# Multi-head cross attention: the last head chunk on halves by batch, its scores copied by ScalarE, and value projections reordered around chunk 0's turned scores

**Profiler page.** How to read it: one execution, slowest core, us unless ns; L and a number is a source line. 1 busy time by engine, 2 the same in 40 slices (tenths; PEclk the granted TensorE clock), 3 DMA queues, 4 the chain that set the end, 5 groups by cost and what they waited for, 6 DMA issues and landing times.

```text
span 44.8 us, 1388 instructions; the slowest of 8 cores (44.0 to 44.8 us)
## 1 busy us (share of the span) xinstructions
PE 40.2 (90%) x566; PEld 30.6 (68%) x566; DVE 27.8 (62%) x76; ACT 20.4 (46%) x39; POOL 18.4 (41%) x45
## 2 busy tenths in 40 slices
PE   0999899999999997999999999999998899999500
PEld 0999785666999985749888538433797776786300
DVE  1780614206972969898596999998995990000800
ACT  0730272085700004279008599994968885004000
POOL 3994006990049976000899708000069900000000
PEclk9999999999999999999999999999999999999999
DMA  0199999999999989899999995200000000000061
GB/s 0 16 253 272 130 284 297 293 303 284 287 301 343 362 307 352 284 343 339 343 322 276 231 214 179 106 24 0 0 0 0 0 15 0 0 0 0 0 233 60
DMA packets 3397, 7.89 MB, mean 176 GB/s; under 512 B 384, under 2 KB 1536, under 8 KB 3392
## 3 DMA queue, kind: packets, MB, share of 16 engines
q1 hardware_dynamic: 3168, 7.59, 57.5%
q10 hardware_dynamic: 224, 0.23, 1.7%
HBM read 7.49 MB, written 0.33 MB: 175 GB/s over the span
## 4 chain that ended last, share of the span: by engine, by line
PE 75%; DMA 9%; ACT 5%; DVE 2%; issue 2%; DVEq 1%
PE ps L332 13%; DMA xq<-in_xq 9%; PE ps L355 7%; PE ps L392 6%; PE ps L340 5%; PE ps L400 5%; PE ps L416 5%; PE ps L442 5%; PE ps L498 5%; PE ps L366 4%; PE ps L387 3%; PE ps L452 2%; PE ps L428 2%; ACT pT L690 2%; ACT pT L623 2%; PE ps L459 2%
## 5 line engine op out<-in xcount | busy, mean ns | idle before, releaser
L332 PE MATMUL ps<-xq,wq 128*128 128x256 f32 (+1 forms) x18 | 5.7, 458 | 0.1
L906 POOL TENSOR_TENSOR s<-s,m_g 128x616 f32<-128x616 f32 (+1 forms) x4 | 3.8, 992 | 3.9 <-ACT s L612 3.9
L504 PE MATMUL ps<-zeros 128*128 128x64 bf16 x76 | 4.2, 242 | 1.1 <-DVE zeros L760 1.1
L332 PEld LDWEIGHTS ps<-xq,wq 128*128 128x128 f32 (+1 forms) x18 | 3.5, 217 | 2.1 <-issue 1.5
L504 PEld LDWEIGHTS ps<-zeros 128*128 128x128 bf16 x76 | 4.1, 132 | 1.1 <-DVE zeros L760 1.1
L623 ACT ACTIVATE pT<-ps 128x1024 f32<-128x1024 f32 x4 | 3.9, 1017 | 0.5 <-PE ps L442 0.5
L752 DVE TENSOR_TENSOR res<-ps,xb 128x160 f32<-128x160 f32 (+1 forms) x3 | 1.0, 374 | 4.5 <-PE ps L498 4.5
L758 DVE COPY wkh<-wk 128x256 f32<-128x256 f32 x8 | 2.7, 391 | 1.6 <-DMA wk<-in_wk 1.5
L606 ACT ACTIVATE qs<-ps,half_of 128x256 f32<-128x256 f32 x6 | 2.4, 474 | 2.6 <-PE ps L332 2.6
L355 PE MATMUL ps<-cc,wkh 128*128 128x154 f32 (+1 forms) x24 | 3.5, 296 | 0.0
L355 PEld LDWEIGHTS ps<-cc,wkh 128*128 128x128 f32 (+1 forms) x24 | 3.2, 172 | 0.2
(11 more groups left out here) (104 smaller groups left out, 87.3 us busy)
## 6 DMA issues: line engine op xcount, KB each, us to landing
wks<-in_wks SPq DMA_DIRECT2D x2, 640.0 KB, 10.0
wv<-in_wv SPq DMA_DIRECT2D x2, 640.0 KB, 14.8
wvs<-in_wvs SPq DMA_DIRECT2D x2, 640.0 KB, 14.4
wk<-in_wk SPq DMA_DIRECT2D x4, 256.0 KB, 8.5
xq<-in_xq SPq DMA_DIRECT2D x2, 288.0 KB, 4.6
cc<-in_cc SPq DMA_DIRECT2D x1, 512.0 KB, 6.8
wo<-in_wo SPq DMA_DIRECT2D x2, 160.0 KB
xn<-in_xn SPq DMA_DIRECT2D x1, 320.0 KB, 14.7
```

What stands on the lines that cost most here:

```text
L332: mm = nc.tensor.matmul(turned_at(c), wq[rows, k, c * 128:(c + 1) * 128], xq[k][:, 0:T2], start=(k == 0), stop=(k == 1))
L504: nc.tensor.matmul(ps[:, 7, 0:WARM], zeros[:, :], zeros[:, 0:WARM], start=True, stop=True)
L906: nc.gpsimd.tensor_tensor(of_group(s_1[:, n - 2, :, :], g), of_group(s_1[:, n - 2, :, :], g), over_keys(m_g, n, g), ALU.add).then_inc(s_su ...
```

**Old kernel.**

- time, median of 3 runs: 48.39 us (46.77 to 52.47)
- profiled execution, its own time: 46.71 us
- its span on the slowest core: 44.8 us (cores 44.0 to 44.8)
- PE busy: 40.2 us, 90% of the span
- DVE busy: 27.8 us, 62%
- ACT busy: 20.4 us, 46%
- POOL busy: 18.4 us, 41%
- chain that ended last: PE 75%, DMA 9%, ACT 5%, DVE 2%, issue 2%

**Task.**

```python
# x (16,128,320), ctx (16,128,512), 20 heads of 16
q = heads(x @ to_q_w)
out = 0
for part, (k_w, v_w) in parts:        # text 77 keys, object 4, others 4, image 43
    k, v = heads(ctx[:, part] @ k_w), heads(ctx[:, part] @ v_w)
    p = softmax(q k^T / sqrt(16))     # over the keys of this part alone
    out += merge(p @ v)
out = out @ to_out_w + to_out_b + x
```

**Patch.** The last chunk (4 heads, 64 columns) is laid out so that rows 0 to 63 of a tile belong to batch item 0 and rows 64 to 127 to item 1. Before, its queries were projected twice (a copy of the 64 columns in each half), and the halves held text keys and image keys. Its query projections become two 64-column matmuls of 128 queries each in place of one 128-column matmul of 256; its keys are two matmuls per group and step; its scores are 8 matmuls over all 120 text and image keys in place of 16 over 77 or 43. The small keys' scores of this chunk become one matmul against a block tile whose other half is cleared. ScalarE copies the last chunk's scores from PSUM to `p_2`; VectorE takes the maxima from the copy, and GpSimd instead of VectorE subtracts them. The DMA of the image value weights comes ahead of those for the small values, and the matmuls of `values_b` are split in two, before and after chunk 0's turned scores, with the small value projection behind them. ScalarE takes the logarithm of the sums ahead of chunk 0's two exponentials, with the copy of the small values between these.

```diff
-        qs = [sb(f"qs{c}", [128, EB, S]) for c in range(NC)]
+        qs = [sb(f"qs{c}", [128, EB, S] if c < 2 else [128, 2, S]) for c in range(NC)]
...
         def scores_at(n):
-            return pair_of((0, 2, 6, 0, 6)[n])
+            return pair_of((0, 2, 0, 6)[n])
+
+        def last_scores_at(b):
+            return pair_of((0, 2)[b])
...
             sp.dma_start(wv[0][:, :, :], wv_d[0]).then_inc(w_v[0], 16)
+            sp.dma_start(wv[1][:, :, :], wv_d[1]).then_inc(w_v[1], 16)
             for g in range(2):
                 sp.dma_start(wvs[:, g, :, :], wvs_d[g]).then_inc(w_vs[g], 16)
-            sp.dma_start(wv[1][:, :, :], wv_d[1]).then_inc(w_v[1], 16)
...
             def project_queries(k, c):
                 rows = slice(0, XC[k])
-                mm = nc.tensor.matmul(turned_at(c), wq[rows, k, c * 128:(c + 1) * 128], xq[k][:, 0:T2],
-                                      start=(k == 0), stop=(k == 1))
+                if c == 2:
+                    for b in range(B):
+                        mm = nc.tensor.matmul(turned_at(2)[b * 64:b * 64 + XC[2], :], wq[rows, k, 256:C],
+                                              xq[k][:, b * S:(b + 1) * S], start=(k == 0), stop=(k == 1))
+                else:
+                    mm = nc.tensor.matmul(turned_at(c), wq[rows, k, c * 128:(c + 1) * 128], xq[k][:, 0:T2],
+                                          start=(k == 0), stop=(k == 1))
...
             def last_keys():
-                for k in range(KC):
-                    text_step(2, k)
-                    image_step(2, k)
+                for g, (first, n) in enumerate(GROUPS):
+                    for k in range(KC):
+                        for b in range(B):
+                            at = g * B * N_TXT + b * n
+                            mm = nc.tensor.matmul(keys_at(2)[b * 64:b * 64 + XC[2], first:first + n], k_weights(g, k, 2),
+                                                  cT[:, k, at:at + n], start=(k == 0), stop=(k == KC - 1))
+                mm.then_inc(k_done[2], 1)
...
+                mm = nc.tensor.matmul(small_at[:, 2 * BLOCK:3 * BLOCK], qu[2][:, :], k_small2[:, :, :].rearrange("p n h -> p (n h)"),
+                                      start=True, stop=True)
...
             def last_scores():
                 for e in range(2):
-                    for b in range(B):
-                        i = e * B + b
-                        for j in range(2):
-                            for at, g in ((scores_at(4), 0), (last_image_scores, 1)):
-                                rows, n = strip_of(g, j), GROUPS[g][1]
-                                mm = nc.tensor.matmul(at[:, j, i * S:i * S + n], qs[2][rows, i, :], kn[rows, b, 0:n],
-                                                      start=True, stop=True)
+                    for j in range(2):
+                        for b in range(B):
+                            rows = strip_of(b, j)
+                            mm = nc.tensor.matmul(last_scores_at(b)[:, j, e * 2 * S:e * 2 * S + N_BIG], qs[2][rows, e, :],
+                                                  kn[rows, :], start=True, stop=True)
...
             pe.wait_ge(small_keys_set, 4)
+            pe.wait_ge(cv_set, 3)
+            pe.wait_ge(w_v[1], 16)
+            values_b((0, 1))
+            pe.wait_ge(last_out, 1)
+            pe.wait_ge(kp_set, 1)
+            turned_scores_of(0)
+            values_b((2, 3))
+            pe.wait_ge(sub_small, 1)
             for g in range(2):
                 pe.wait_ge(w_vs[g], 16)
                 mm = small_part(g, wvs, vs_at)
             mm.then_inc(vs_done, 1)
-            pe.wait_ge(sub_small, 1)
-            pe.wait_ge(sub_2, 1)
-            pe.wait_ge(kp_set, 1)
-            turned_scores_of(0)
+            pe.wait_ge(z_row, 2)
+            turn_maxima(1)
             pe.wait_ge(vs_out, 1)
-            pe.wait_ge(cv_set, 3)
-            pe.wait_ge(w_v[1], 16)
-            values_b((0, 1, 2, 3))
             pe.wait_ge(sel_set, 2)
             small_sums()
-            pe.wait_ge(z_row, 2)
-            turn_maxima(1)
...
             scores_out(3)
+            act.wait_ge(s_done[4], 1)
+            nc.scalar.activation(p_2[:, :, :], score_blocks(4), ACT.Copy).then_inc(last_out, 1)
             first_exponentials(3)
...
-            act.wait_ge(vs_done, 1)
-            nc.scalar.activation(vs_part[:, :], vs_at, ACT.Copy).then_inc(vs_out, 1)
             act.wait_ge(sub_2, 2)
             nc.scalar.activation(p_2[:, :, :].rearrange("p i k -> p (i k)"), p_2[:, :, :].rearrange("p i k -> p (i k)"),
                                  ACT.Exp, scale=SCALE).then_inc(exp_2, 1)
-            exponentials(0)
-            exponentials(1)
             for n in range(2):
                 act.wait_ge(s_sum[n], 2)
             act.wait_ge(sum_small, 1)
             nc.scalar.activation(..., ACT.Ln).then_inc(z_log, 1)
+            exponentials(0)
+            act.wait_ge(vs_done, 1)
+            nc.scalar.activation(vs_part[:, :], vs_at, ACT.Copy).then_inc(vs_out, 1)
+            exponentials(1)
...
-            dve.wait_ge(s_done[4], 1)
-            maxima_of(4, [score_blocks(4, g) for g in range(2)])
...
+            dve.wait_ge(last_out, 1)
+            maxima_of(4, [of_group(p_2, g) for g in range(2)])
...
-            dve.wait_ge(s_max[4], 1)
-            last_differences(1)
             maxima_beside_queries(0)
-            last_differences(0)
             first_sums(3)
             first_sums(2)
-            dve.wait_ge(exp_2, 1)
-            nc.vector.tensor_reduce(of_unit(z_g, 4, 0), of_group(p_2, 0), AX_X, ALU.add).then_inc(sum_2, 1)
...
             for n in (3, 2):
+                if n == 2:
+                    pool.wait_ge(small_keys_set, 4)
+                    nc.gpsimd.tensor_copy(kp[:, :, :, N_LEFT:N_LEFT + N_SML], kx[:, :, :, 1, N_BIG:S]).then_inc(kp_set, 1)
...
+            pool.wait_ge(last_out, 1)
+            pool.wait_ge(s_max[4], 1)
+            for g in range(2):
+                nc.gpsimd.tensor_tensor(of_group(p_2, g), of_group(p_2, g), over_keys(m_g, 4, g), ALU.add).then_inc(sub_2, 1)
             pool.wait_ge(exp_small, 1)
```

More of the change, by code:

```diff
@@ L104, in build @@
         q_pad = sb("q_pad", [128, 2 * 128])
-        qs = [sb(f"qs{c}", [128, EB, S]) for c in range(NC)]
+        qs = [sb(f"qs{c}", [128, EB, S] if c < 2 else [128, 2, S]) for c in range(NC)]
         qt = [sb(f"qt{c}", [128, EB, S]) for c in range(2)]
-        qu = [sb(f"qu{c}", [XC[c], B, S]) for c in range(NC)]
+        qu = [sb(f"qu{c}", [128, B, S] if c < 2 else [128, S]) for c in range(NC)]
         kx = sb("kx", [128, 2, 2, B, S])
         kp = sb("kp", [128, 2, 2, S])
-        kn = sb("kn", [128, B, N_TXT])
+        kn = sb("kn", [128, N_BIG])
         ks_part = sb("ks_part", [128, C])
         k_small = sb("k_small", [128, 2 * B, N_SML, HP])
-        k_small2 = sb("k_small2", [XC[2], B, N_SML, HP])
+        k_small2 = sb("k_small2", [128, N_SML, B * HP])
         p_small = sb("p_small", [128, NC * BLOCK])
@@ L153, in build @@
         qs_out, ind_set, qu_set = [sem(f"qs_out{c}") for c in range(NC)], sem("ind_set"), sem("qu_set")
+        rest_cleared = sem("rest_cleared")
+        last_out = sem("last_out")
         wk_set = [sem(f"wk_set{c}") for c in range(NC)]
@@ L192, in query_weights @@
                      view(xq[k][:, T2:], (128, 2), (1, HP), (HP, HD))),
-                    (view(wq[rows, k, 256:], (XC[2], 2), (HD, HP // 2), (1, HD)),
-                     view(xq[k][:, T2 + 256:], (0, 2), (1, HP // 2), (HP // 2, HD))))
+                    (view(wq[rows, k, 256:], (HD, HP // 2), (1, HD)),
+                     view(xq[k][:, T2 + 256:], (1, HP // 2), (HP // 2, HD))))
         def half_queries(c, e):
+            if c == 2:
+                return qs[2][:, e, :]
             return qs[c][:, e * B:(e + 1) * B, :].rearrange("p b q -> p (b q)")
@@ L208, in turned_at @@
         def turned_at(c):
-            return ps[:, 3 + c, 0:T2]
+            return ps[:, 3 + c, 0:T2 if c < 2 else S]
         def keys_at(c):
@@ L220, in maxima_at @@
         def maxima_at(c):
-            return ps[:, (0, 7)[c], 0:S]
+            return ps[:, 7, 0:S]
         def spread_at(n):
@@ L231, in outputs_of @@
             return ps[:, n, RESULTS[n][1]]
-        last_image_scores = pair_of(2)
-        ks_at, ks_turned, small_at = (ps[:, n, :] for n in (5, 5, 1))
+        ks_at, ks_turned, small_at = (ps[:, n, :] for n in (5, 5, 6))
         va_at, vb_at, vs_at, sums_at, last_turned, last_heads = (
-            ps[:, 4, 0:C], ps[:, 5, 0:C], ps[:, 5, 0:C], ps[:, 6, 0:S], pair_of(0), ps[:, 6, 0:S])
+            ps[:, 4, 0:C], ps[:, 5, 0:C], ps[:, 6, 0:C], ps[:, 6, 0:S], pair_of(0), ps[:, 6, 0:S])
         def of_group(x, g):
@@ L245, in score_blocks @@
             first, width = (0, N_BIG) if g is None else GROUPS[g]
+            if n == 4:
+                return view(last_scores_at(0)[:, 0, first:], (2 * S, 2 * EB), (1, width))
             at = scores_at(n)
```

(63 more changed lines are left out.)

**Estimate beforehand.** TensorE, busy for 90% of the span, was taken as the bound; its savings sum to 1.4 us, of which waiting for ScalarE's exponentials leaves 0.7 us: 46.7 us minus 0.7 us gives 46.0 us, range 45.2 to 47.2 us.

**Effect.** Change in run time: -1.1%.

| | before | after |
|---|---|---|
| median of 6 runs | 47.40 us (46.71 to 52.47) | 46.41 us (46.02 to 48.96) |
| ratio of undisturbed runs | 1 | 0.9893, 95% interval 0.9847 to 0.9938 |
| PE busy (slowest core) | 40.2 us | 39.2 us |
| DVE / ACT / POOL busy | 27.8 / 20.4 / 18.4 us | 26.6 / 20.7 / 20.1 us |

The change made the kernel faster by 1.1%, some 0.5 us of 46.7. The three runs behind the 48.39 us of the table ahead included ones lengthened by a disturbance, so the ratio is the number to read.

A forecast was written before the change was run, and what follows sets the result against it.

The forecast's parts named there:

- 0.6 to 0.9 us less: TensorE, last chunk's six query projection passes, at most 1.9 us: two halves beside each other should save about half.
- Half of the last scores' 1.07 us: TensorE, last chunk's scores: passes drop from 32 to 16, so about half of 1.07 us goes.
- The small scores: TensorE, small score matmul: half of one more goes, perhaps 0.2 us.
- What takes part of it back: GpSimd's and ScalarE's longer chain makes TensorE wait before the group sums, leaving 0.7 us of the 1.4 us.
- ScalarE's exponentials of chunk 0: ScalarE, behind subtraction, last exponential and logarithm: end near 30.7 us instead of 30.4 us; group sums near 30.8 us.
- a start 0.6 us earlier: GpSimd, start of its work: about 0.6 us earlier, with its subtractions ending near 26.8 us.
- GpSimd's added subtraction of 1.9 us: GpSimd, last chunk's scores: a third pair of subtractions adds 1.92 us, in series ahead of the last exponential.
- The way to the other side: GpSimd's and ScalarE's chain comes 1.5 us later than counted, time 47.6 us; slower by over 2% given 0.12.
- The last keys: TensorE, last chunk's keys: twice the passes over fewer columns, beside VectorE's maxima; no gain, up to 0.2 us lost.

**Why the prediction was partly right: direction and order of the stages, not the sum.**

The forecast was 0.7 us off a baseline of 46.7 us, a ratio of 0.985, to 46.0 us with a range of 45.2 to 47.2 us. Measured was a ratio of 0.9893 (0.9847 to 0.9938) and a median of 46.41 us, inside the range. The direction was right and the size about 0.2 us too large, which hides larger errors that cancelled. Read against the median of 48.39 us that stood in the table before, 46.0 us would be a fall of 4.9%; that difference was never in the sum. The baseline was taken from one execution near the fastest (46.71 us), where the medians of the kernel before in the three sets of runs were 47.40, 47.20 and 46.76 us.

**Main cause of the gain: fewer score passes on TensorE, half of the last scores' above all, made usable by the new order.** From the second group of scores to the group sums all cores took 13.91 us before and 13.58 us after. With the last scores computed twice, so that TensorE spends on them what it did before, the stretch took 14.00 us; with the new layout but the old order it took 14.01 us, and the ratio to the kernel before was 0.9976 (0.9927 to 1.0025). With either part taken away the gain is gone. In the old order with the new layout TensorE only waits: 0.40 us for ScalarE's copy of the small values and 0.35 us for the maxima of chunk 1. The new order with the whole old layout was not run, nor were the small scores put back alone.

**The step that failed: "0.6 to 0.9 us less" in the query projections, carried in full to the end.** The last chunk's projections went from 6 passes of 256 columns in 1.69 us to 12 passes of 128 columns in 1.10 us. So the block itself gave 0.6 us, the lower end of the forecast, and none of it can be seen to arrive: the second group of scores started at 17.12 us before and 17.23 us after, in the median of the cores, and at 16.97 to 17.31 us (17.13 us in the mean, the execution after among them) in the five kernels and repeats with the short block that were profiled. The next matmuls need the key weights, which come by DMA and are rearranged by VectorE. With 6 passes put back, the projections ended 0.41 us later and the second group of scores still started at 17.29 us, against 17.31 us without; the time moved by 0.12 us, within the intervals, and in another set of runs with the same 6 passes the ratio to the kernel before was 0.9827, no slower than without them.

The chain of waits ran back to the weights' DMA on seven of the eight cores with the short block and on three with the longer one. In the executions of before and after it did so on two and on five; after, TensorE idled for VectorE's copies on four of the five (0.2 to 1.2 us). The time is that of the slowest core, and in each of the six profiles with the new layout that could be compared, the one with the passes put back among them, that core was one that the weights held: a shorter block does nothing for it. The prediction had the chain of core 1 alone, on which the projections ended last (11.15 us, the others 10.11 to 10.88 us) and the keys followed without a gap. The trace of before had shown the risk in the two cores whose chain ran back to the weights and in the 1.5 us that VectorE waited for them on core 1.

One part stays open. In the profiles of before and after the projections ended at the same time, 10.28 and 10.27 us, because the twelve passes ahead of the shortened block, which the change left alone, took 3.79 us after in place of 3.17 us (medians). That differs between cores and executions (medians of 3.25 to 3.79 us in the profiles of the new layout). So this pair alone doesn't show the 0.6 us ending in the wait for the weights; the pair with and without the 6 passes does, for 0.41 us and in one execution of each.

The Trainium skill, in "TensorEngine Tiling (Array Packing)", section "Theoretical Speedup", gives up to 2x for a dimension of 64 or less. The trace agrees with "up to": 1.69 us to 1.10 us is 1.54x.

**The score passes were priced about right.** Half of the last scores' 1.07 us was forecast to go; they took 0.68 us after, 0.39 us less. The small scores, forecast at 0.2 us less, went from 1.42 to 1.12 us on core 1, 0.3 us less. So TensorE had 0.7 us less to do in the stretch and idled for 0.41 us of it, which leaves about the 0.33 us measured.

**What takes part of it back was named rightly in its order, wrongly in its size and its cause.** The forecast had ScalarE's exponentials of chunk 0 end near 30.7 us and the group sums start near 30.8 us; on core 1 they did, at 30.77 and 30.82 us. But it counted on a start 0.6 us earlier, where the second group of scores started 0.3 us earlier on core 1 and not at all in the median of the cores. Two errors cancelled: less or no gain ahead, and 0.33 us instead of about 0.1 us in the stretch. It also laid the loss on GpSimd's added subtraction of 1.9 us. With this subtraction left out the stretch stayed 13.58 us. TensorE's small values end within 0.1 us of ScalarE's first exponential; the copy of these values and the second exponential follow one after the other, and the group sums wait for that. When GpSimd is relieved, ScalarE waits 0.17 us for TensorE; when TensorE is loaded, ScalarE waits 0.18 us for it too. Freeing both at once, which might give up to the 0.41 us that TensorE now waits (0.30 us ahead of the small values' sum and 0.11 us ahead of the group sums), was not tried.

**The way to the other side didn't come about.** The chain of GpSimd and ScalarE was on time. The last keys, for which up to 0.2 us of loss was allowed, took 1.13 us instead of 1.19 us, ahead of a wait for VectorE's maxima.

**What to carry to other kernels.**

Before a saving on the busiest engine is counted, ask on every core what its next instruction waits for, not only on the core whose chain is shown. Here 0.6 us of shorter matmuls brought nothing that can be seen, in good part because the weights for the next ones came late on other cores, though one core's chain showed TensorE without a gap. Fewer passes and a new order can be worth 0.33 us together and nothing when either is taken away (14.00 and 14.01 us), and a chain of waits that runs through an engine doesn't prove that the engine limits: taking its work away left 13.58 us.

**What the runs showed of the hardware.**

The stretch up to the group sums repeated to 0.01 us over the eight cores in most of the profiled executions, and to 0.03 us in one; one core of another was 0.27 us off. Its start moves by over 1 us, on the latest cores with the weights' DMA: in the two profiled executions of the kernel after, the second group of scores started between 16.70 and 18.56 us, depending on the core. So an effect of 0.3 us behind the loads is read more sharply from one trace than from ten timed runs. And two column halves beside each other didn't double the rate: 12 passes of 128 columns took 1.10 us, 92 ns each, where 6 passes of 256 columns took 1.69 us, 0.28 us each; twice the rate would be 0.85 us. The same twelve passes ahead of them took 3.29 us on one core and 4.13 us on another of the same execution, both at a granted clock of 1.00.
